# Moving a score copy, a block of scaled logits and one mask row in ScalarE's order of work

## What was changed

Row 13 moves from head 3's part to head 2's (on TensorE and ScalarE alike). On ScalarE, the copy of the later chunks' scores moves from behind two blocks and two mask rows of head 0's part to its start; the block `above(H, 0, 3)` moves from the start of head 3's part to head 2's. TensorE's place for the score matmuls stays.

```diff
-        ROWS = (range(5, 8), range(8, 11), range(11, 13), range(13, T))
+        ROWS = (range(5, 8), range(8, 11), range(11, 14), range(14, T))
...
                 if h == 2:

                     act.wait_ge(s_u, H)
+                if h == 0:
+                    got(4)
+                    for c in range(1, C):
+                        part = slice((c - 1) * GRP, (c - 1) * GRP + H)
+                        last = af(hTc[part, :], bank[4][part, :], ACT.Copy)
+                    last.then_inc(ev["score"], 1)
                 rows = list(ROWS[h])
-                if h == H - 1:
-                    above(H, 0, 3)
-                quads = ((2, 3), (2, 3), (1, 2), ())[h]
+                quads = ((2, 3), (2, 3), (1, 2, 3), ())[h]
                 for j in range(3):
-                    if h == 0 and j == 2:
-                        got(4)
-                        for c in range(1, C):
-                            part = slice((c - 1) * GRP, (c - 1) * GRP + H)
-                            last = af(hTc[part, :], bank[4][part, :], ACT.Copy)
-                        last.then_inc(ev["score"], 1)
                     for q in quads[j:j + 1]:
                         above(h + 2, (h + 2) % H, q)
                     for r in rows[j:j + 1]:
                         mask_rows(r)
```

## What the kernel has to compute

```python
# N = 2048 nodes, 128 features, H = 4 heads of D = 32
Wh  = (h @ W.T + b).reshape(N, H, D)
src = einsum('nhd,hd->nh', Wh, a[:, :D]);  dst = einsum('nhd,hd->nh', Wh, a[:, D:])
e   = leaky_relu(src[:, None, :] + dst[None, :, :], 0.2)
att = softmax(where(adj[:, :, None] == 1, e, -9e15), axis=1)
x   = x + einsum('ijh,jhd->ihd', att, Wh).reshape(N, H * D)
# then: x + 8-expert mixture (top 2), x + second attention, x + routed feed-forward
```

## Baseline

| | before |
|---|---|
| median of 3 runs | 628.24 us (628.22 to 632.04) |
| the profiled execution's own time | 632.04 us |
| its span in the profile | 630.3 us |
| TensorE matmul busy | 542.1 us (86%) |
| VectorE busy | 516.3 us (82%) |
| ScalarE busy | 372.2 us (59%) |
| GpSimd busy | 178.9 us (28%) |
| chain that ended last | TensorE 46%, VectorE 31%, ScalarE 10%, issue 5% |

### Its profile

One profiled execution on the slowest core, in us unless ns is written; L12 is line 12 of the kernel. 1 busy time (PEld: TensorE's weight loads), 2 busy tenths in 40 slices (PEclk: granted clock), 3 DMA queues, 4 the chain that ended last, 5 costly groups with the idle time before them and its releaser, 6 DMA issues.

```text
span 630.3 us, 13281 instructions
## 1 busy us (share of the span) xinstructions
PE 542.1 (86%) x5082; PEld 429.6 (68%) x5082; DVE 516.3 (82%) x907; ACT 372.2 (59%) x756; POOL 178.9 (28%) x186
## 2 busy tenths in 40 slices
PE   1979777999999999799998897999996855899985
PEld 1768674978866877667686565578886645567753
DVE  6799999997797756899849728999999899999630
ACT  1699795768885787586755745542331401566473
POOL 3311000165311201984522010021315000364941
PEclk9989896989998999899998899899999688799999
DMA  6485930022245346999598215020201844476750
GB/s 141 88 166 109 260 83 1 18 86 85 89 133 197 107 133 219 221 212 237 110 209 97 68 23 180 2 68 0 68 1 42 298 144 141 121 224 190 211 178 18
DMA packets 48857, 78.36 MB, mean 124 GB/s; under 512 B 5406, under 2 KB 24870, under 8 KB 48794
## 3 DMA queue, kind: packets, MB, share of 16 engines
q1 hardware_dynamic: 30714, 52.02, 26.2%
q0 software_dynamic: 15488, 22.02, 20.5%
q10 hardware_dynamic: 2592, 3.48, 1.9%
HBM read 80.61 MB, written 22.06 MB: 163 GB/s over the span
## 4 chain that ended last, share of the span: by engine, by line
PE 46%; DVE 31%; ACT 10%; issue 5%; POOL 3%; DMA 2%; SPq 1%; ACTq 0%; POOLq 0%; DVEq 0%
DVE arena L1641 17%; PE bank L698 13%; PE bank L710 10%; PE bank L627 10%; PE bank L867 4%; ACT arena L1143 3%; DVE arena L1464 3%; ACT ysb L1095 2%; POOL x L550 2%; DVE arena L1468 1%; PE bank L824 1%; DMA routed_sums<-in_wsT 1%; PE bank L603 1%; PE bank L576 1%; PE bank L808 1%
## 5 line engine op out<-in xcount | busy, mean ns | idle before, releaser
L483 POOL TENSOR_TENSOR x<-x,ysb 128x512 f32<-128x512 f32 x36 | 75.9, 2107 | 245.5 <-ACT ysb L1095 233.5
L1143 ACT ACTIVATE arena<-heads,nd 128x512 bf16<-128x512 f32 x176 | 111.8, 720 | 21.4 <-PE bank L627 21.0
L698 PE MATMUL bank<-hTc,arena 128*128 128x512 f32 x192 | 95.9, 656 | 5.6 <-ACT reg_c L1084 5.6
L1641 DVE SCALAR_TENSOR_TENSOR arena<-reg_b,nd,arena 128x1536 f32<-128x1536 f32 x48 | 92.0, 1977 | 0.0
L710 PEld LDWEIGHTS bank<-arena,reg_c 128*128 128x128 f32 x768 | 87.6, 192 | 4.8 <-issue 4.7
L710 PE MATMUL bank<-arena,reg_c 128*128 128x128 f32 x768 | 88.5, 276 | 0.0
L1084 ACT ACTIVATE reg_c<-bank,b 128x512 f32<-128x512 f32 x96 | 65.3, 687 | 25.8 <-PE bank L698 25.7
L627 PEld LDWEIGHTS bank<-reg_b,arena 128*128 128x128 bf16 x1536 | 73.4, 99 | 7.0 <-DVE arena L1497 4.0
L627 PE MATMUL bank<-reg_b,arena 128*128 128x99 bf16 x1536 | 74.6, 211 | 3.8 <-DVE arena L1497 3.8
L1095 ACT ACTIVATE ysb<-bank,comb 128x128 f32<-128x128 f32 x128 | 36.5, 367 | 65.5 <-PE bank L913 39.9
L698 PEld LDWEIGHTS bank<-hTc,arena 128*128 128x128 f32 x192 | 39.2, 211 | 52.7 <-issue 44.3
(11 more groups left out here) (195 smaller groups left out, 844.7 us busy)
## 6 DMA issues: line engine op xcount, KB each, us to landing
maskT<-routed_sums SPq DMA_DIRECT2D x48, 256.0 KB, 3.2
reg_c<-in_adj POOLq DMA_DIRECT2D x16, 512.0 KB, 7.1
arena<-in_w1T SPq DMA_DIRECT2D x16, 512.0 KB, 3.9
arena<-in_w2T SPq DMA_DIRECT2D x16, 512.0 KB, 4.8
routed_sums<-in_wsT SPq DMA_DIRECT2D x32, 256.0 KB, 5.5
routed_sums<-in_wrT POOLq DMA_DIRECT2D x32, 256.0 KB, 12.7
arena<-routed_sums SPq DMA_DIRECT2D x32, 256.0 KB, 3.0
routed_sums<-ident POOLq DMA_DIRECT2D x4, 1024.0 KB, 12.7
```

The costliest lines, as they stand in the source:

```text
L483: nc.gpsimd.tensor_tensor(xi, xi, ysb[:, e % 3, :].rearrange("p (t d) -> p t d", d=P), ALU.add).then_inc(s_acc, 1)
L698: mm(bank[b][:, :], w1[:, s, e % 2, c * P:(c + 1) * P], hTc[:, :], start=True, stop=True).then_inc(full[b], 1)
L1143: last = af(ind[:, q, b, j, :], sbc[:, h, :], ACT.Relu, bias=nd[:, q * QT + j, h:h + 1], scale=BIG)
L1641: last = v.scalar_tensor_tensor(p, row, nd[:, t, h:h + 1], p if h else maskT[:, t, columns], ALU.max, ALU.mult)
```

## Measured

Change in run time: +1.2%.

| | before | after |
|---|---|---|
| median, first comparison | 629.54 us (4 runs) | 637.80 us (4 runs) |
| median, second comparison, measured later | 631.11 us (13 runs) | 638.20 us (4 runs) |
| profiled execution's own time | 632.04 us | 638.30 us |
| its span | 630.3 us | 636.5 us |

The ratio is 1.0118 (95% interval 1.0073 to 1.0165) in the first comparison and 1.0124 (1.0072 to 1.0177) in the second: the change makes the kernel slower by about 1.2%. Over all 37 executions of the changed kernel in the first comparison, the four of the table and its profiled one among them, the times run from 633.28 to 642.62 us, with a median of 637.74 and a mean of 637.33 us. That mean over the 629.83 us of the four runs before is 1.012; the two medians of the table alone would give 1.013.

A forecast was written before the change was run, and what follows sets the result against it. VectorE was taken to bound the stretch (busy 37.66 of 38.52 us). Delays of 9.4 us, less 3.55 idle, plus about 1 for head 1's products, put the sums 6 to 7 us later: 628.24 + 6.8 = 635.0 us, range 632.0 to 638.0.

The forecast's parts named there:

- ScalarE stands 4.9 us at the copy, since the score matmuls end at 53.90 us: Behind head 0's sums, ending about 49.0 us, the moved score copy waits 4.9 us for matmuls TensorE runs from 52.87.
- The block and mask row 13, 4.5 us, go ahead of the sums against a slack of 0.15 us: Ahead of head 3's sums: 2.55 us of scaled logits plus 1.93 us of mask copy, against about 0.15 us slack.
- Idle time of about 3.55 us absorbs part: ScalarE's idle time ahead of head 2's sums absorbs 3.55 us of the 9.4 us delay, not much more.
- TensorE's row 7 comes near 60 us, head 1's products end near 67, and the wait for them gives about 1 us back to the delay: Late mask copies free TensorE's banks late; products of about 5.8 us end near 67, not 61.2, adding about 1 us delay.
- Nothing comes back after 89 us: ScalarE's queue after 89 us had already drained before the transposes at 97.61, so the work moved out saves nothing there.
- The rest shifts whole: After the first normalised chunk, the rest of the kernel starts later by the full delay, 6.8 us in the sum.
- later waits take the shift up: Rival: later transfer and GpSimd waits absorb the shift, only 1 us reaching the end, about 629 us; within 1% 0.37.
- 628.24 + 6.8 = 635.0 us: Whole kernel: starting time 628.24 us plus a 6.8 us shift from head 3's late sums; slower by over 1% 0.60.

## Review

### Why the prediction was right, and which terms of it were off

The main cause: the change makes ScalarE reach head 3's sums 6.5 us later (94.07 against 87.56 us), and VectorE, which sets the time in this stretch (busy 37.66 of 38.52 us) and had its sums 0.15 us before it wanted them, stands idle 6.3 us. ScalarE is busy 37.90 of 45.03 us up to that point and was busy 33.65 of 38.52: 4.25 us more work, and 2.26 us more of waiting. The same stretch after the change, with the columns of the rows further down:

```profile
49.04:94.07 45.03, 37.68 (x545) 35.53 (x542) 39.16 (x64) 37.90 (x56) 5.09 (x8) 0.92 0.66 157
```

With the work put back behind the sums, and the score matmuls moved ahead on TensorE so that the early copy finds them done, the kernel took 631.23 us against 631.11 before, and VectorE waited for these sums no more. With the whole change it took 637.80 against 629.54, and 638.20 against 631.11.

- *ScalarE stands 4.9 us at the copy, since the score matmuls end at 53.90 us.* Right: it stood 4.92 us. With the whole change, moving these matmuls ahead on TensorE cut the stand to 0.3 us and VectorE's wait from 6.3 to 3.9 us. ScalarE ran none of its later copies meanwhile: mask rows 5 and 6, transposed by 50.06 us, were copied only from 58.36 us. The Trainium skill, page "TensorE: Matmul & The Clock Gate", table at its head, gives ScalarE a queue of 8 instructions in strict order; the trace agrees as to the order, and no run here shows the depth.
- *The block and mask row 13, 4.5 us, go ahead of the sums against a slack of 0.15 us.* Right, and a little too large: from the last eviction of head 2's sums to the first of head 3's, start to start, two kernels that had them moved took 13.15 us, against 9.11 before, 4.0 us more. Moved without the copy they made VectorE wait 4.4 us, and the block alone made it wait 2.7 us, with 0.5 and 0.7 us of these from head 2's products, which came later in those two executions.
- *Idle time of about 3.55 us absorbs part.* Right in kind, and for the stand alone: the copy moved by itself (4.9 us of standing, then 1.9 us for head 1's products) made VectorE wait 2.9 us, while the block moved by itself was not absorbed at all. The idle time lay before the moved work and behind the copy, and only what is delayed ahead of it can be paid from it. The term was too small: the wait of 0.76 us for head 2's products went too, where the prediction had "not much more" than 3.55.
- *TensorE's row 7 comes near 60 us, head 1's products end near 67, and the wait for them gives about 1 us back to the delay.* Row 7 was transposed from 59.53 us. The products ended at 68.19 us, since they took 7.00 us where 5.8 was put in, and ScalarE waited 1.3 us, some tenths more than predicted. The granted clock was 0.80 from 61.2 to 68.2 us; while the same products ran in the kernel before, from 54.75 to 61.24 us, it was 1.00. The prediction did not count this. Another 0.4 us came behind it, while ScalarE issued its own transfers (0.80 us idle against 0.42).
- *Nothing comes back after 89 us.* Right: ScalarE's shorter queue (two mask rows instead of three) ended at 95.21 + 3.87 = 99.08 us, and the transposes that need VectorE's result came at 103.91 us.
- *The rest shifts whole.* Right: 532.7 us from these transposes to the end of the span before, 532.6 after. What would have saved the time, that later waits take the shift up, did not come.
- *628.24 + 6.8 = 635.0 us.* The mis-sized terms nearly cancel: the prediction's sum of delays less idle time is 6.8 us, and ScalarE came 6.5 us late. That the total lies so near is in part luck. The measured 637.80 is 2.8 us above and just inside the range of 632 to 638; the second median, 638.20, is just outside. Part of the difference is the start: the kernel before had a median of 629.54 us with one run more, and of 631.74 and 631.11 in the later measurements: the three runs that the sum started from were at the low end. As a ratio, 635.0 / 628.24 = 1.0108 was forecast, and 1.0118 and 1.0124 measured.

Left open: the share of the loss that is not VectorE's wait, if any. The waits of the two profiled executions with the whole change are 6.3 and 4.9 us, the losses in median 8.3 and 7.1 us, and the intervals hold all of these.

### What to carry to other kernels

Ask of an engine that is idle 13% of a stretch (4.87 of 38.52 us here) where its idle time lies: only a delay ahead of the gap is paid from it, and work put between the gap and the next result that others wait for costs nearly its full length (4.0 us for 4.5 here), even on an engine that is busy 59% of the span. Before a consumer's copy is moved up, look at where its producer stands in the other engine's order, and move both or neither. A slack can be read directly: the end of the eviction beside the start of the instruction that uses it (0.15 us here).

### What the runs showed of the hardware

A gap in TensorE's work was followed here by products at a lower clock, and not to the same extent each time. Before the change the granted clock between 61.2 and 68.2 us was 1.00, the upper of the two levels, 2.4 GHz. After the change, behind an idle stretch of TensorE of 5.6 us (from 53.90 to 59.53 us in the first profiled execution), it was 0.80 in the first and 0.87 in the second, a mix of the two levels. Head 1's 64 products took 7.00 and 6.32 us there, 7.54 us with the copy alone moved (0.69 in these 7 us), and 1.53 + 4.28 = 5.81 us before, where a short wait for VectorE parted them and they ran from 54.75 to 61.24 us, with a clock of 1.00 in this stretch too. The windows 61.20 to 68.20 us of before, after and the second run of the change (us, busy us with counts of PE, PEld, DVE, ACT and POOL, granted clock, DMA share, GB/s):

```profile
61.20:68.20 7.00, 5.93 (x113) 5.46 (x110) 6.72 (x12) 6.58 (x11) 1.13 (x3) 1.00 0.68 149
```

```profile
61.20:68.20 7.00, 7.00 (x70) 6.75 (x69) 6.72 (x12) 5.67 (x9) 0.53 (x1) 0.80 0.43 77
```

```profile
61.20:68.20 7.00, 7.00 (x78) 6.88 (x76) 6.69 (x13) 6.34 (x10) 0.53 (x1) 0.87 0.48 75
```

Right behind the idle stretch of the first of these two executions the clock was 0.50, the lower level, 1.2 GHz, and from 66.2 to 70.5 us it was 1.00 again:

```profile
59.50:61.20 1.70, 1.67 (x17) 1.62 (x18) 1.56 (x5) 1.70 (x3) 0.00 (x0) 0.50 0.00 0
```

The Trainium skill, page "TensorE: Matmul & The Clock Gate", Part 1, says that TensorE's clock is throttled by default and released by its activity. These rows agree.

The kernel before has such a place too, at head 2's products. Behind a gap of 2.73 us they took 2.20 + 5.00 = 7.20 us. With the copy early but its score matmuls ahead of it, and the block and row 13 in their old places, a gap of 2.74 us stood there, and they took 1.53 + 4.28 = 5.81 us. The same stretch in these two:

```profile
70.50:78.10 7.60, 7.18 (x67) 6.61 (x68) 7.38 (x13) 3.29 (x6) 0.00 (x0) 0.78 1.03 334
```

```profile
70.50:78.10 7.60, 6.17 (x74) 5.97 (x75) 7.43 (x13) 4.01 (x7) 0.00 (x0) 1.00 1.03 305
```

What made the difference between the two is not shown.

The spread between executions of one and the same kernel was wider than I had counted on: 627.5 to 636.4 us for the kernel before, against 628.2 to 632.0 in its first three runs. From the transposes of the first normalised chunk to the end, six of the eight traces took 532.4 to 533.5 us, and two took 528.4 and 531.2 (the whole change with the score matmuls ahead, and the block alone). So in this kernel a difference of 3 us is read better from a wait in the trace than from two single times.
